# Gate weights loaded over 128 partitions on one queue, in the order in which they are used

## The edit

Each gate-weight table goes to all 128 partitions in one transfer for each of the three detail kinds (one in all for the average), with a source whose outermost dimension has stride 0, so that the four images read the same bytes in turn. Before it was one transfer for each image over 32 partitions. All of them are issued from SyncE's queue, between the images and the parameters, in the order average, level 2, level 1, level 0; ScalarE issues none. Per level three transfers count 3 x 16 on the semaphore in place of four.

```diff
-        def load_detail(queue, l, src, b):
-            queue.dma_start(WD[l][0][b * RB:(b + 1) * RB, :].rearrange("p (k n) -> p k n", k=3),
-                            src.rearrange("(k g n) o -> g k (n o)", k=3, g=RB)).then_inc(wd_loaded[l], 16)
+        def load_detail(queue, l, src):
+            once = src.rearrange("(k g n) o -> g k (n o)", k=3, g=RB)
+            n = 3 * WD[l][1] * WD[l][2]
+            for k in range(3):
+                queue.dma_start(WD[l][0][:, k * n:(k + 1) * n],
+                                once[:, k].unsqueeze(0).broadcast_to([IMG, RB, n])).then_inc(wd_loaded[l], 16)
+
+        def load_average(queue):
+            once = wa.rearrange("(g n) o -> g (n o)", g=RB)
+            queue.dma_start(wa_sb,
+                            once.unsqueeze(0).broadcast_to([IMG] + list(once.shape))).then_inc(wa_loaded, 16)
...
             sp.dma_start(img[:, 3072:4096], x[1, :, 1024:2048]).then_inc(x_loaded1b, 16)
-            for b in (0, 1):
-                load_detail(sp, 0, wd3, b)
+            load_average(sp)
+            load_detail(sp, 2, wd1)
+            load_detail(sp, 1, wd2)
+            load_detail(sp, 0, wd3)
             sp.dma_start(par[:, :], params[:, :]).then_inc(par_loaded, 16)
...
-            for b in range(IMG):
-                act.dma_start(wa_sb[b * RB:(b + 1) * RB, :], wa.rearrange("(g n) o -> g (n o)", g=RB))\
-                   .then_inc(wa_loaded, 16)
-            for l, src in ((2, wd1), (1, wd2)):
-                for b in range(IMG):
-                    load_detail(act, l, src, b)
-            for b in (2, 3):
-                load_detail(act, 0, wd3, b)
...
-                    dve.wait_ge(wd_loaded[l] if l < 3 else wa_loaded, IMG * 16)
+                    dve.wait_ge(*((wd_loaded[l], 3 * 16) if l < 3 else (wa_loaded, 16)))
```

## The program it belongs to

```python
img = x[..., 0]; cur = img; details = []
for _ in range(3):
    cur, h, v, d = _dwt2(cur)
    details.append((h, v, d))
aw = jax.nn.sigmoid(cur.reshape(B, -1) @ Wa + ba)            # Wa: 1024 x 1
rec = cur * aw[:, :, None]
for (h, v, d), (Wd, bd) in zip(reversed(details), [(Wd1, bd1), (Wd2, bd2), (Wd3, bd3)]):
    flat = jnp.stack([h, v, d], axis=1).reshape(B, -1)       # 3*1024, 3*4096, 3*16384
    w = jax.nn.softmax(flat @ Wd + bd, axis=-1)              # three gates per image
    rec = _idwt2(rec, h * w[:, 0, None, None], v * w[:, 1, None, None], d * w[:, 2, None, None])
h = rec
h = h + attn(layernorm(h))        # W_in, causal conv, silu, W_x, W_dt, linear recurrence, W_out
h = h + ffn(layernorm(h))         # quantised w1, gelu, w2
```

## The kernel as it stood

| | us |
|---|---|
| median of 3 runs | 310.48 |
| the profiled execution's own time | 311.41 |
| its span (first to last instruction) | 309.6 |
| VectorE (DVE) busy | 267.5 (86%) |
| TensorE (PE) busy | 218.4 (71%) |
| ScalarE (ACT) busy | 146.2 (47%) |
| GpSimd (POOL) busy | 99.8 (32%) |
| mean granted TensorE clock | 0.906 of full speed |
| VectorE idle until gate weights had landed | 6.8, in 2 waits |

### One profiled run, no edit

One profiled execution on the slowest core, in us unless ns is written; L12 is line 12 of the kernel. 1 busy time (PEld: TensorE's weight loads), 2 busy tenths in 40 slices (PEclk: granted clock), 3 DMA queues, 4 the chain that ended last, 5 costly groups with the idle time before them and its releaser, 6 DMA issues.

```text
span 309.6 us, 2591 instructions
## 1 busy us (share of the span) xinstructions
PE 218.4 (71%) x816; PEld 138.3 (45%) x816; DVE 267.5 (86%) x479; ACT 146.2 (47%) x159; POOL 99.8 (32%) x72
## 2 busy tenths in 40 slices
PE   0000299588989469957959999927959965971985
PEld 0000134433557158613437758816448851420663
DVE  5973999999887389999999939999999497898995
ACT  0100012824752948761635396370319245995950
POOL 0000004900341651941074413771324030002992
PEclk9999999969999959995989999986996996895599
DMA  7999800000020005001001010101000000000123
GB/s 251 211 259 269 322 0 0 0 0 1 2 68 0 1 0 171 0 0 34 0 0 37 0 34 0 37 0 34 0 0 0 1 2 0 0 0 1 36 109 129
DMA packets 8222, 15.55 MB, mean 50 GB/s; under 512 B 1521, under 2 KB 3825, under 8 KB 8209
## 3 DMA queue, kind: packets, MB, share of 16 engines
q1 hardware_dynamic: 6896, 13.46, 14.9%
q10 hardware_dynamic: 1312, 1.93, 2.8%
HBM read 11.20 MB, written 2.10 MB: 43 GB/s over the span
## 4 chain that ended last, share of the span: by engine, by line
DVE 52%; PE 20%; issue 10%; ACT 7%; DMA 7%; ACTq 2%; POOL 1%; DVEq 0%; POOLq 0%
PE ps L466 9%; DMA wave<-in_wd 7%; DVE small L1202 5%; PE ps L487 5%; DVE arena L1018 4%; DVE arena L1038 4%; DVE arena L1041 4%; DVE arena L1046 4%; DVE arena L1037 4%; DVE arena L916 3%; PE ps L454 3%; DVE arena L1049 3%; DVE lh L996 2%; PE ps L636 2%; DVE small L977 2%
## 5 line engine op out<-in xcount | busy, mean ns | idle before, releaser
L454 PE MATMUL ps<-xnT,winT 128*128 128x512 f32 x128 | 61.9, 634 | 12.3 <-DVE arena L1018 9.5
L454 PEld LDWEIGHTS ps<-xnT,winT 128*128 128x128 f32 x128 | 25.6, 204 | 43.0 <-issue 29.8
L487 PE MATMUL ps<-woutT,wave 128*128 128x256 f32 x128 | 33.2, 424 | 11.2 <-DVE img L1059 7.9
L1018 DVE SCALAR_TENSOR_TENSOR arena<-ps,par,arena 128x510 f32<-128x510 f32 (+2 forms) x48 | 35.4, 745 | 4.1 <-ACT arena L693 2.8
L374 POOL TENSOR_TENSOR wave<-arena 128x512 f32<-128x512 f32 x16 | 24.7, 1545 | 35.1 <-DVE arena L1049 24.4
L487 PEld LDWEIGHTS ps<-woutT,wave 128*128 128x128 f32 x128 | 27.4, 216 | 16.8 <-DVE img L1059 8.2
L350 POOL TENSOR_TENSOR small<-small 128x4 f32<-128x4 f32 x8 | 9.0, 1123 | 64.9 <-DVE small L985 64.7
L362 POOL TENSOR_TENSOR arena<-arena,gates 128x512 f32<-128x512 f32 x16 | 23.6, 1510 | 18.0 <-issue 12.2
L430 PE MATMUL ps<-small,ones_blk 128*128 128x9 f32 (+2 forms) x6 | 1.4, 313 | 36.4 <-DVE lh L916 36.4
L333 POOL TENSOR_TENSOR x_low<-arena,x_high 128x1024 fp32r<-128x1024 f32 x4 | 9.8, 2452 | 45.6 <-ACT x_high L710 45.6
L1041 DVE TENSOR_TENSOR_SCAN arena<-arena 128x256 f32<-128x256 f32 x32 | 24.1, 802 | 0.4
(11 more groups left out here) (128 smaller groups left out, 460.4 us busy)
## 6 DMA issues: line engine op xcount, KB each, us to landing
img<-in_x SPq DMA_DIRECT2D x4, 512.0 KB, 5.6
gates<-gate_row SPq DMA_DIRECT2D x16, 128.0 KB, 2.3
out<-img SPq DMA_DIRECT2D x7, 256.0 KB, 2.1
wave<-in_wd SPq DMA_DIRECT2D x2, 576.0 KB, 12.2
wave<-in_wd ACTq DMA_DIRECT2D x2, 576.0 KB, 19.7
arena<-in_w_x SPq DMA_DIRECT2D x1, 1024.0 KB, 22.0
arena<-in_w_dt_t SPq DMA_DIRECT2D x1, 1024.0 KB, 26.7
winT<-in_w_in_t SPq DMA_DIRECT2D x1, 1024.0 KB, 22.9
```

What stands on the lines that cost most here:

```text
L454: last = nc.tensor.matmul(bank(X0 + m % 2 if part == 0 else DZ[m]), lhsT=winT[:, c:c + P], rhs=xnT[:, k * NTOK + g * GRP:k * NTOK + (g + 1 ...
L487: return nc.tensor.matmul(bank(b)[:, 0:SIDE], lhsT=y[n // ROWS][:, at:at + P], rhs=woutT[:, m * SIDE:(m + 1) * SIDE], start=m == 0, stop=m ...
L1018: ins = V.scalar_tensor_tensor(dst[:, :, j:], src[:, :, 0:SIDE - j], w, dst[:, :, j:], MUL, ADD)
```

## Forecast, written ahead of the run

The prediction took VectorE's two waits for gate weights at the start as the bound: 310.48 - 6.8 (stops removed) + 0.3 (a rest) = 304.0 us, 8 times in 10 between 302.6 and 306.8.

## On the chip

The edit cost 6.5% of the run time.

| | before | after |
|---|---|---|
| median | 310.22 us (309.31 to 311.26, 4 runs) | 330.03 us (328.37 to 331.72, 4 runs) |
| span of the profiled execution | 309.6 us | 328.1 us |

The ratio after to before is 1.0647, with a 95% interval of 1.0601 to 1.0693: the kernel became 19.8 us slower. The forecast was 304.0 us.

A forecast was written before the change was run, and what follows sets the result against it.

The forecast's parts named there:

- The step that failed: Loads behind the images: same bytes moved, so by the old slices' rates 5.2 MB have passed at about 21.6 us.
- What bounds the start: VectorE sets the pace and stops for gate weights, 1.71 us before the level-1 and 5.08 us before the level-0 product.
- the 6.5 that were forecast: Whole kernel: 6.8 us of VectorE stops removed, less 0.3 us for a rest, taking 310.48 to 304.0 us.
- the landing time: Gate weights: all in at about 21.6 us, before VectorE without stops would want the level-0 weights at about 22.1.
- The 0.3 us allowed for a rest: VectorE at the start: both stops nearly vanish, with 0.3 us allowed for what is left of them.
- a shift at the start reaches the end: After the loads the engines wait on each other, so VectorE's 6.8 us lead should last to the end.
- The way to slower: One queue with these sources runs at 190 GB/s; fold matrices land at 38.6, VectorE keeps its stops, about 312 us.
- The width of the range: Kernel time: 8 times in 10 between 302.6 and 306.8 us.
- the 3% for slower: Kernel time: chance 0.03 of slower, beside 0.92 for faster by over 0.5% and 0.05 for within 0.5%.

## Afterwards

### Why the prediction was wrong

**The main cause.** The new transfers describe their source as 4 copies x 32 rows x n, and the 4 in front let only 4 of the 16 DMA engines work. All times here are from the start of the profiled span. From 10 to 22 us the DMA share was 0.26 at 93 GB/s, where before the change it was 1.06 at 236 GB/s. VectorE's product with these weights (the level-0 product) could start at 45.55 us and not at 28.93, and VectorE, which sets the pace, stood for 23.5 us. With the same stride-0 dimension put behind the 32 rows (the weights then land beside the wrong images, so this only times the transfers) the rate in that stretch was 391 GB/s, there was no wait, and the kernel took 303.8 us (before 310.6); with other rows and no stride of 0, but still a 4 in front, it took 330.7 us. The packets of the level-0 weights kept 4.0 engines busy with 4 in front, 8.1 with 8 copies in front (314.6 us) and 16.2 with 16 (305.2 us).

**The step that failed** is the one that took the rate of the new transfers from the old ones. The prediction added up the GB/s of the slices of the kernel before until 5.2 MB (images and gate weights) had passed, and came to 21.6 us. It reasoned that the same bytes move. But the diff changes the shape of each transfer, and the old rates were those of transfers with 32 or 128 partitions in front. "The same bytes" fixes the sum; how many engines share it is set by the access pattern. The rule stood in the Trainium skill ("DMA: Bandwidth & Descriptors", "Rules for kernel authors") and could have been laid beside the diff; the broadcast in it was the one operation that no row of before had a duration for.

**What bounds the start** was named rightly: VectorE waited twice for gate weights, 1.71 and 5.08 us. With all gate weights on SyncE's queue in the order of need, but one transfer for each image, the two stops shrank to one of 2.30 us, and the kernel took 306.4 us, 1.6% less than before (0.8 to 2.4%), with every image's weights in place. So the part of the change that moves queue and order gains, 4.2 us of the 6.5 that were forecast.

**Even there the landing time was 2.6 us off**: the product started at 24.2 us against 21.6. Three parts are in the trace. Behind the images those transfers ran at 218 GB/s, where the slices added up had a mean of 230, so that 5.2 MB had passed at 22.1 us; the last packet of the level-0 weights ended at 23.0; and the product started 1.2 us after it (0.8 us in the kernel before). The prediction took the moment when 5.2 MB have passed for the moment when VectorE can start. The 0.3 us allowed for a rest was too little for this.

**That a shift at the start reaches the end** was right, with the sign turned: the level-0 product came 16.6 us later, and the span ended 18.5 us later. The 1.8 us on top were not foreseen. TensorE had a gap from 83.66 to 87.01 with little work in it, the granted clock was 0.50 from 87 to 91 us, and six projections took 5.49 us, where at a clock of 1.00 four had taken 1.98. The run with other rows and a 4 in front bears this out: there the level-0 product came 18.8 us later than before, these projections ran at 1.00, and the product behind the convolution came 18.7 us later, with nothing on top. What brings the clock down no run isolates, and such a loss need not reach the end: with 8 copies in front the projections ran at the lower clock and 1.7 us were lost at the same place, but the level-0 product came 3.5 us later than before and the span ended only 3.3 us later. The medians differ by 1.3 us more than the spans, within the spread of the single runs (the profiled one of before took 311.41 us, its median is 310.22).

**The way to slower** that the prediction named, a single queue held to the worst slices' 190 GB/s with 312 us, had the right direction but less than a tenth of the size: 1.5 us more were forecast for it, and 19.8 were measured. It looked for the floor in rows of the old transfers, and the new ones ran at 93. The width of the range and the 3% for slower rested on the same step.

### What to carry to other kernels

Before a transfer is merged or broadcast, write down the outermost dimension of both its sides: 4 in front cost three quarters of the DMA engines here and 8 half of them, 16 copies in front or 32 rows in front cost none. A DMA share near a simple fraction (0.26) with an unchanged rate for each busy engine (22 GB/s) is the mark of it in a profile. A share near 1 doesn't clear a transfer: with 8 copies in front it stood at 1.04 because other loads filled the other engines, and only a window in which the transfer is alone (0.55) showed the eight. Look for such a window, or count the packets by their size. Rates read from a trace belong to the shapes that made them, and may not be lent to a transfer of another shape.

### What the runs showed of the hardware that was not expected

With all engines busy the rate still depends on the shape. From 13 to 15.5 us only level-0 gate weights moved, in packets of the same size: first as transfers for one image (32 partitions each), then with sixteen copies in front, then with the rows in front and the copies behind:

```profile
13.00:15.50 2.50, 0.00 (x0) 0.00 (x0) 2.46 (x4) 0.00 (x0) 0.00 (x0) 1.00 1.01 206
```

```profile
13.00:15.50 2.50, 0.00 (x0) 0.00 (x0) 2.46 (x5) 0.00 (x0) 0.00 (x0) 1.00 1.02 251
```

```profile
13.00:15.50 2.50, 0.00 (x0) 0.00 (x0) 2.46 (x4) 0.00 (x0) 0.00 (x0) 1.00 1.01 418
```

The Trainium skill ("SBUF — State Buffer", "Door 1: The DMA port swizzle") says that partitions 0 to 31 reach 8 of the 16 ports that DMA writes through. The 206 against 418 GB/s agree with that, but no run here separates the writing side from the reading side, and why sixteen copies in front, over all 128 partitions, stayed at 251 is open.

Transfers on few engines and the matrices of the fold (the two loads of 1 MB that SyncE issues behind the gate weights) slow each other down, though the counts add up to the 16 engines. With 4 in front the two together moved 220 GB/s from 26 to 34 us (4.0 and 12.8 engines), with 8 copies in front 221 from 13 to 22 us. Alone, the matrices moved 386 GB/s from 22 to 25 us in the kernel with 16 copies in front, and the weights 194 GB/s on eight engines. The cause stays open.

A queue whose first transfers use few engines holds up the others behind it. SyncE was blocked for 18.46 us at one pair of issues, and for most of 36 to 44 us twelve engines had nothing to do.
